# Interference stage: who clamps the pair sums, GpSimd or VectorE

## The edit

The three clamps of a half leave GpSimd's sequence. VectorE does each of them, in place, right before the first mixing step that reads its run; it waits for GpSimd's sum of that run, then for its own clamp. Sizes and arithmetic stay the same (3, 2 and 1 pairs of 256 columns).

```diff
@@ VectorE
+            def clamp(k, r):
+                at, count = CLAMPS[r]
+                dve.wait_ge(paired, PAIRING * k + 3 * r + 3)
+                nc.vector.tensor_scalar(dots[:, k % 2, at:at + count, :], dots[:, k % 2, at:at + count, :], 1.0, -1.0,
+                                        ALU.min, ALU.max).then_inc(clamped, 1)
+                dve.wait_ge(clamped, len(RUNS) * k + r + 1)
+
             def mix(k):
...
                     if r > run:
-                        dve.wait_ge(clamped, len(RUNS) * k + r + 1)
+                        clamp(k, r)
                         run = r
@@ GpSimd
-                def clamp(r, at, count):
-                    pool.wait_ge(paired, PAIRING * k + 3 * r + 3)
-                    nc.gpsimd.tensor_scalar(into[:, at:at + count, :], into[:, at:at + count, :], 1.0, -1.0,
-                                            ALU.min, ALU.max).then_inc(clamped, 1)
-
...
                 for r, (at, i, count) in enumerate(RUNS):
                     times(spare[r], 1, i, count)
-                    if r:
-                        clamp(r - 1, *CLAMPS[r - 1])
                     times(into[:, at:at + count, :], 0, i, count)
                     add(r, at, count)
-                clamp(2, *CLAMPS[2])
```

More of the change, by code:

```diff
@@ L1302, in pairs @@
                     if r:
-                        clamp(r - 1, *CLAMPS[r - 1])
+                        pool.wait_ge(paired, PAIRING * k + 3 * r)
                     times(into[:, at:at + count, :], 0, i, count)
                     add(r, at, count)
-                clamp(2, *CLAMPS[2])
             def fold(k):
```

## The computation

```python
R = einsum('bnd,ned->bne', attn_r, int_Wr) - einsum('bnd,ned->bne', attn_i, int_Wi)
I = einsum('bnd,ned->bne', attn_r, int_Wi) + einsum('bnd,ned->bne', attn_i, int_Wr)
phase = arctan2(Ii * Rj - Ri * Ij, Ri * Rj + Ii * Ij)     # for each pair i, j of the 4 vectors
f = cos(phase) * strength[..., None]
sup_r = einsum('bijd,bjd->bd', f, R)
sup_i = einsum('bijd,bjd->bd', f, I)
norm = sqrt(sum(sup_r ** 2 + sup_i ** 2, axis=-1, keepdims=True) + 1e-08)
```

## The kernel as it stood

| | before |
|---|---|
| time, median of 3 runs | 3165.69 us (3165.07 to 3168.05) |
| the profiled execution, its own time | 3163.3 us |
| its span | 3161.5 us |
| PE busy | 2876.9 us (91%) |
| DVE (VectorE) busy | 1752.7 us (55%) |
| ACT (ScalarE) busy | 956.1 us (30%) |
| POOL (GpSimd) busy | 1172.6 us (37%) |
| mean granted TensorE clock, share of full | 0.96 |

### One profiled run, no edit

How to read it: one execution, slowest core, us unless ns; L and a number is a source line. 1 busy time by engine, 2 the same in 40 slices (tenths; PEclk the granted TensorE clock), 3 DMA queues, 4 the chain that set the end, 5 groups by cost and what they waited for, 6 DMA issues and landing times. The chain is left out here.

```text
span 3161.5 us, 33627 instructions
## 1 busy us (share of the span) xinstructions
PE 2876.9 (91%) x12240; PEld 2283.3 (72%) x12240; DVE 1752.7 (55%) x1502; ACT 956.1 (30%) x1220; POOL 1172.6 (37%) x589
## 2 busy tenths in 40 slices
PE   7999999999999999999899999949999599995497
PEld 6877878788787787878766666637887487784374
DVE  3235233642223524254227877789999448888525
ACT  3235232532223523253212222212222233333234
POOL 0125130300013413030016666656556467887300
PEclk9999999999999999999999999969999899998698
DMA  3223224453332223345432222425664633331300
GB/s 141 93 89 104 97 90 148 139 199 126 114 100 93 93 100 109 130 138 202 140 100 74 80 79 75 138 62 167 177 176 133 199 100 94 97 103 57 127 20 8
DMA packets 358901, 356.66 MB, mean 113 GB/s; under 512 B 22100, under 2 KB 293348, under 8 KB 357222
## 3 DMA queue, kind: packets, MB, share of 16 engines
q1 hardware_dynamic: 280216, 313.83, 30.8%
q10 hardware_dynamic: 77488, 40.90, 4.4%
q0 software_dynamic: 1056, 0.08, 0.1%
HBM read 281.33 MB, written 73.40 MB: 112 GB/s over the span
## 5 line engine op out<-in xcount | busy, mean ns | idle before, releaser
L311 DVE TENSOR_TENSOR w_lo<-w_raw,w_hi 128x1024 fp32r<-128x1024 f32 x272 | 375.2, 1380 | 845.5 <-ACT w_hi L246 844.8
L246 ACT ACTIVATE w_hi<-w_raw 128x1024 fp32r<-128x1024 f32 x272 | 287.3, 1057 | 776.7 <-PE acc L422 776.6
L422 PE MATMUL acc<-moving_hi,w_hi 128*128 128x512 f32 x1152 | 455.1, 395 | 44.2 <-DVE w_lo L311 43.0
L422 PE MATMUL acc<-moving_lo,w_hi 128*128 128x512 f32 x1152 | 451.3, 392 | 0.0
L422 PE MATMUL acc<-moving_hi,w_lo 128*128 128x512 f32 x1152 | 451.0, 392 | 0.0
L908 POOL TENSOR_TENSOR qkv_prod<-q,k 128x2048 f32<-128x2048 f32 x64 | 293.7, 4602 | 409.1 <-ACT k L586 253.1
L661 PE MATMUL qkv_ps<-moving_hi,s_in 128*128 128x512 f32 x1280 | 416.1, 406 | 22.7 <-DVE b_two L741 16.7
L422 PE MATMUL acc<-h_hi,w_hi 128*128 128x512 f32 x1024 | 402.9, 393 | 19.3 <-DVE w_lo L311 19.3
L422 PE MATMUL acc<-h_hi,w_lo 128*128 128x512 f32 x1024 | 400.0, 391 | 0.0
L422 PE MATMUL acc<-h_lo,w_hi 128*128 128x512 f32 x1024 | 399.9, 390 | 0.0
L369 POOL TENSOR_TENSOR colsum<-colsum,z 128x512 f32<-128x512 f32 x64 | 82.7, 1292 | 773.1 <-ACT z L238 764.6
(11 more groups left out here) (186 smaller groups left out, 4489.8 us busy)
## 6 DMA issues: line engine op xcount, KB each, us to landing
w_raw<-in_w_stream SPq DMA_DIRECT2D x274, 512.0 KB, 3.3
s_in<-encoded SPq DMA_DIRECT2D x512, 128.0 KB, 2.4
attended<-attn_staged ACTq DMA_DIRECT2D x128, 256.0 KB, 3.5
a_in<-attended SPq DMA_DIRECT2D x256, 128.0 KB, 2.2
encoded<-staged SPq DMA_DIRECT2D x48, 512.0 KB, 3.9
z<-in_x_stream SPq DMA_DIRECT2D x12, 1024.0 KB, 7.8
encoded<-squares SPq DMA_DIRECT2D x16, 512.0 KB, 3.8
ri<-in_w_int SPq DMA_DIRECT2D x6, 1024.0 KB, 7.4
```

The costliest lines, as they stand in the source:

```text
L246: nc.scalar.activation(w_hi[:, u, :, :], w_raw[:, u, :, :], ACT.Copy).then_inc(hi_ready, 1)
L311: nc.vector.tensor_tensor(w_lo[:, u, :, :], w_raw[:, u, :, :], w_hi[:, u, :, :].bitcast(F32), ALU.subtract).then_inc(lo_ready, 1)
L422: last = nc.tensor.matmul(acc[:, c, :], a[:, s % 2, kk, c * P:(c + 1) * P], b[:, k, :], start=(k == 0 and n == 0), stop=(k == KT - 1 and n ...
```

## Forecast, written ahead of the run

The prediction took VectorE to pace the interference stage; clamps of 3.4 us per tile against up to 4.1 returned nearly cancel, and collisions add 2.3 us per tile, over 8 tiles plus 18 us: 3184 us, range 3163 to 3199.

## Timing with the edit

Run time stayed within half a per cent, up by 0.46%.

The change makes the kernel slower: 3179.25 us in the median of 5 runs (3177.98 to 3183.27) against 3165.69 us, a ratio of 1.0046 with a 95% interval of 1.0031 to 1.006. The profiled execution took 3178.0 us; its span is 3176.2 us, 14.7 us more than before.

A forecast was written before the change was run, and what follows sets the result against it.

The forecast's parts named there:

- That VectorE and not TensorE is the pace: Interference stage: TensorE looks like the bound but VectorE paces it; lengthening VectorE's loop through a tile should lengthen the stage.
- The clamps' own work: VectorE, per half tile: three clamps taken from GpSimd cost at most about 1.7 us, 3.4 us per tile.
- The return from shorter waits: VectorE's waits for GpSimd before the units, first coefficient and second run shrink, giving back up to 4.1 us per tile.
- The collision: Four of six clamps per tile wait about 0.7 us for GpSimd's running product and hold GpSimd: plus 2.3 us per tile.
- The number of tiles: Interference stage: the loss per tile was taken over 8 tiles, making plus 18 us.
- The way to the other side: Clamps don't collide, GpSimd's last chain loses 1.7 us, waits vanish in every tile, about 8 us: 3158 us; faster 0.08.

## Review

### Why the prediction was nearly right, and where its reasoning was not

**The main cause.** The kernel got slower because VectorE sets the pace of the interference, and each clamp on it that starts beside a running GpSimd operation was held until that ended. A tile took 49.68 us in place of 47.64. In it VectorE spends 7.00 us on six clamps. Unheld, the three sizes took 0.55, 0.42 and 0.29 us (the 0.42 in a kernel in which that clamp no longer met GpSimd's fold), with the starts 1.36 us for a half and 2.7 for a tile; so 4.3 us of the 7.00 are holding, more than the whole loss of 2.04 us. The direct proof is the kernel with the same clamps in a form that was never held, with an accumulator output: the longest took 954 ns in place of 2342, the shortest was longer than before, and the kernel took 3158.76 us, 20.5 us less than the change and 0.16% less than the kernel before.

**That VectorE and not TensorE is the pace.** Right. It was argued from TensorE's waits for inputs negated behind VectorE's square sums. With the clamps left out everywhere a tile fell to 45.15 us and these waits fell to 1.2 us; with the change they are 18.0 us. After the change TensorE was busy for 41.20 of 44 us in the stretch from 2816 us, 94% of it, and still followed VectorE. One detail of the argument was misread: VectorE's two waits for fresh squares, 18.3 us, were taken to have the loop between them. Both stand in the first tile (17.10 us at 2568.05 and 1.21 us at 2580.52), so the loop runs behind them, in all later tiles, which makes the argument stronger.

**The clamps' own work**, put at 3.4 us per tile at most: it was 2.7, a bound that held.

**The return from shorter waits**, put at up to 4.1 us: the three idle times did vanish, 0.66 + 1.97 + 1.34 = 3.97 us. Not foreseen was another 0.9 us: the weighing (VectorE's product of R and I with the coefficients) of the second half is no longer held by GpSimd, 2.29 us against 3.23. Nor was it seen where the longest of the three idle times, 1.97 us before the first coefficient, came from. Rows of the kernel before, VectorE first, then GpSimd:

```profile
2886.33 2.33 DVE L1232 TENSOR_TENSOR ri<-ri,c_sum 128x2048 f32<-128x2048 f32 x1
```

```profile
2886.46 3.35 POOL L1280 TENSOR_TENSOR unit<-unit 128x512 f32<-128x512 f32 x1
2889.78 0.83 POOL L1294 TENSOR_SCALAR pair_dots<-pair_dots 128x768 f32<-128x768 f32 x1
```

VectorE's own weighing held GpSimd's product of the second run (3.35 us, against 1.29 us in the half before), and GpSimd's clamp of the first run stood behind that product, though its sum had been ready since 2886.51. A clamp on VectorE needs only the sum, so this wait goes.

**The collision.** The kind was right, and it carried the forecast. The size was not: four held clamps at 0.7 us plus something for GpSimd were put at about 3.0; it was 4.3. Four of the six clamps were indeed held, but for 1.0, 1.0, 0.5 and 1.8 us, the longest being a clamp of 512 columns that met GpSimd's fold and took 2.24 us. This error of 1.3 us was made up for by the 0.9 us of the weighing and the 0.7 us that the clamps' own work was put too high. So it is in part luck that the net of plus 2.3 us per tile came near to the measured 2.0.

**The number of tiles.** The tile's loss was counted eight times. It acts in the seven steps between tiles, and the first of these grew by 1.18 us only (46.95 to 48.13), since the first tile's wait before its second units gave more back (2.21 to 0.76 us); the chain behind the last tile grew by 1.1 us. 3184 us was forecast, 3179.25 measured.

**The reading that failed.** The forecast booked the shorter waits as what VectorE gets back because GpSimd no longer clamps. That holds at most in part. With the clamps on both engines the kernel took 3177.02 us, as with the change within the spread of the runs: the two waits inside the mixing vanish there too, because a VectorE that is later finds the sums ready; the wait before the units and the held weighing stay, and the clamps are held less (5.36 us against 7.00), which evens it out. The relief of GpSimd is worth 20.8 us where VectorE has no clamps (3143.14 us against 3163.97), and nothing measurable where it has them. The two halves of the change don't add up; they have to be priced in the order in which they're made.

**The way to the other side**, no collision and 3158 us: the collision was there, so its premise failed. The kernel with the unheld form took 3158.76 us, but that doesn't confirm its sum. It is 5.2 us less than the kernel before beside it, where about 8 was named; and its clamps took 4.33 us per tile, where unheld plain ones would take 2.7.

**What stays open.** No kernel had plain clamps on VectorE that were never held, and none moved GpSimd's clamp ahead of the product that stood before it. The profiled execution of the kernel without clamps took 3148.2 us, its other three runs about 3143.1. In the profiled one the interference's first square sums start at 2573.33, against 2568.05 before, and the attention stage ahead of it already ends 5.4 us later, in code that no edit touches. That is the size of the difference; that the other three runs were without it is likely and not shown, for they left no trace.

### What to carry to other kernels

Before a piece of work is moved from GpSimd to VectorE, look at what GpSimd runs at the moment where the piece will stand: a short SBUF-to-SBUF `tensor_scalar` took 0.4 us in a gap and 2.2 us beside a 2.3 us fold. Put such work where the other engine waits anyhow, in one instruction, or in a form that isn't held. Either brought this kernel back to about its former time (3160.55 and 3158.76 us against 3163.97). And a wait on the pacing engine is no sure saving: it shrinks by itself as soon as that engine gets more to do.

### What the hardware showed that was not expected

- A held VectorE instruction is recorded as long, not as late. The clamp of 512 columns took 0.42 us in one kernel and 2.24 us in another for the same work, with no idle time beside it; only the min and max of a line show it, or a second kernel in which its neighbour differs.
- The holding goes both ways, and can come back. VectorE's weighing held a GpSimd sum of 512 columns (3.23 us in place of 1.29), and the rest of that sum then held VectorE's next clamp (1.53 us in place of 0.55).
- The form with an accumulator takes a second instruction of 80 to 86 ns and is slower by itself (0.95, 0.68 and 0.41 us for 768, 512 and 256 columns against 0.55, 0.42 and 0.29), yet the whole kernel gained 20.5 us by it.
- One clamp's length changed by 1.8 us (2.24 to 0.42) by an edit to the other half of the tile.
